# GATv2 edge pass: three VectorE steps issued over a whole group of 512 columns instead of in two halves

## What was changed

Each of the three steps becomes one instruction over 128 x 512 where there were two over 128 x 256. What they compute, the semaphores that they wait for and the increments that they give stay the same.

```diff
                     def weigh(v, m, of):
                         eng.wait_ge(used.sem, used.at(1) + m)
-                        weights = in_portion(alpha[:, :], v).rearrange("p s (h o) -> p s h o", o=1)
-                        for k in range(0, GROUP, GROUP // 2):
-                            part = slice(k * D, (k + GROUP // 2) * D)
-                            ins = eng.tensor_tensor(mix[:, v % MIXES, part].rearrange("p (k h d) -> p k h d", h=heads, d=dim),
-                                                    rows[:, of, v, part].rearrange("p (k h d) -> p k h d", h=heads, d=dim),
-                                                    weights[:, k:k + GROUP // 2, :, :].to_broadcast([P, GROUP // 2, heads, dim]), ALU.mult)
-                        ins.then_inc(mixed.sem, 1)
+                        eng.tensor_tensor(mix[:, v % MIXES, :].rearrange("p (k h d) -> p k h d", k=GROUP, h=heads),
+                                          rows[:, of, v, :].rearrange("p (k h d) -> p k h d", k=GROUP, h=heads),
+                                          in_portion(alpha[:, :], v).rearrange("p s (h o) -> p s h o", o=1).to_broadcast([P, GROUP, heads, dim]),
+                                          ALU.mult).then_inc(mixed.sem, 1)
...
                             eng.wait_ge(zed.sem, zed.at(2) + n)
-                            for half in (zz[:, 0:WIDE // 2], zz[:, WIDE // 2:WIDE]):
-                                ins = eng.scalar_tensor_tensor(out=half, in0=half, scalar=SLOPE, in1=half, op0=ALU.mult, op1=ALU.max)
-                            ins.then_inc(reduced.sem, 1)
+                            eng.scalar_tensor_tensor(out=zz, in0=zz, scalar=SLOPE, in1=zz, op0=ALU.mult, op1=ALU.max).then_inc(reduced.sem, 1)
...
-                            a = att[:, :].rearrange("p (o d) -> p o d", o=1).to_broadcast([P, GROUP // 2, D])
+                            a = att[:, :].rearrange("p (o d) -> p o d", o=1).to_broadcast([P, GROUP, D])
                             eng.wait_ge(reduced.sem, reduced.at(1) + n * 3)
-                            for k in range(0, GROUP, GROUP // 2):
-                                half = over_groups(zz)[:, k:k + GROUP // 2, :]
-                                ins = eng.tensor_tensor(half, half, a, ALU.mult)
-                            ins.then_inc(reduced.sem, 1)
+                            eng.tensor_tensor(over_groups(zz), over_groups(zz), a, ALU.mult).then_inc(reduced.sem, 1)
```

## What the kernel has to compute

```python
def _gatv2(x, Wl, bl, Wr, br, att, bias, src, dst, heads, outc, concat):
    n = x.shape[0]
    xl = (x @ Wl + bl).reshape(n, heads, outc)
    e_feat = jax.nn.leaky_relu(xl[src] + (x @ Wr + br).reshape(n, heads, outc)[dst], NEG_SLOPE)
    logits = jnp.einsum('ehc,hc->eh', e_feat, att)
    m = jax.ops.segment_max(logits, dst, num_segments=n)
    a = jnp.exp(logits - m[dst])
    denom = jax.ops.segment_sum(a, dst, num_segments=n)
    a = a / denom[dst]
    out = jax.ops.segment_sum(xl[src] * a[:, :, None], dst, num_segments=n)
    ...
# layers 1 and 2: heads=4, outc=32; layer 3: heads=1, outc=128
```

## Where the time went without the edit

| | |
|---|---|
| median of 3 runs | 6339.32 us (6336.57 to 6349.24) |
| the profiled execution | 6336.57 us, its span 6334.8 us |
| VectorE busy (DVE) | 4740.3 us, 75% |
| TensorE busy (PE) | 4503.7 us, 71% |
| GpSimd busy (POOL) | 3740.0 us, 59% |
| ScalarE busy (ACT) | 2700.9 us, 43% |
| GATv2 gathers, line 1624, all three layers | 2496, mean 977 ns each, shortest 940 ns |
| idle ahead of these gathers under "issue" | 741.8 us in 2434 gaps |
| VectorE's wait for gathered rows at line 1866 | layers 1 and 2: none shown; layer 3: 19.9 us in 15 waits |
| halves of 128 x 256, each x1248 | 1852: mean 421 ns; 1869: 421 ns; 1878: 426 ns |

### Profiler output for the unedited kernel

The page is one execution under the profiler, slowest core; times in us unless marked ns, Lnnn a source line. Parts: engine busy times, 40 slices in busy tenths (PEclk is TensorE's granted clock), DMA queues, the critical chain, the costliest instruction groups (busy, mean ns, idle before and its releaser), DMA issues. The chain is left out here.

```text
span 6334.8 us, 127623 instructions
## 1 busy us (share of the span) xinstructions
PE 4503.7 (71%) x25366; PEld 3485.1 (55%) x25375; DVE 4740.3 (75%) x10745; ACT 2700.9 (43%) x6587; POOL 3740.0 (59%) x3881
## 2 busy tenths in 40 slices
PE   0587887887488799577777747777766577777746
PEld 0466666665366555466656645555555466565623
DVE  3677777776766612888888879888887888888843
ACT  0244444444455300255555544455545355555530
POOL 1478888886133000677777647777773677777710
PEclk9778888888799899666666666566666666666668
DMA  1366666667244286333333213333321233333225
GB/s 49 90 181 188 179 179 174 183 179 175 74 134 134 67 283 209 88 87 92 91 91 87 81 51 88 87 92 91 90 83 40 82 82 84 85 85 85 74 93 179
DMA packets 577626, 723.59 MB, mean 114 GB/s; under 512 B 89995, under 2 KB 424672, under 8 KB 576926
## 3 DMA queue, kind: packets, MB, share of 16 engines
q1 hardware_dynamic: 305030, 352.76, 18.3%
q0 software_dynamic: 123968, 277.70, 16.2%
q10 hardware_dynamic: 148056, 86.42, 5.1%
HBM read 595.96 MB, written 120.58 MB: 113 GB/s over the span
## 5 line engine op out<-in xcount | busy, mean ns | idle before, releaser
L1624 POOL DMA_INDIRECT rows<-scratch_gat,index x2496 | 2439.1, 977 | 1317.3 <-issue 741.8
L810 POOL DMA_INDIRECT rows<-scratch_kv,index_ring x832 | 1033.8, 1243 | 303.8 <-issue 248.9
L2010 PE MATMUL sums<-mix,vhot 128*128 128x128 f32 x4992 | 1091.7, 387 | 2.9 <-issue 0.3
L1955 PE MATMUL sums<-xr_part,hot_t 128*128 x7524 | 999.7, 284 | 92.4 <-DVE hot_t L1763 65.1
L2010 PEld LDWEIGHTS sums<-mix,vhot 128*128 128x128 f32 x4992 | 933.3, 279 | 51.2 <-issue 1.7
L1955 PEld LDWEIGHTS sums<-xr_part,hot_t 128*128 128x128 bf16 x7524 | 771.9, 125 | 284.1 <-issue 130.4
L1691 ACT ACTIVATE moved_sums<-sums x624 | 372.6, 597 | 1201.0 <-PE sums L2010 1077.6
L1681 ACT ACTIVATE vhot<-iota,edge_local 128x128 f32<-128x128 f32 x2496 | 788.9, 390 | 0.0
L1245 PE MATMUL sums<-at_hot,lo_hot 128*128 128x200 f32 x2496 | 688.3, 432 | 4.0
L1245 PEld LDWEIGHTS sums<-at_hot,lo_hot 128*128 128x128 f32 x2496 | 524.0, 241 | 66.8 <-issue 30.9
L2006 PE MATMUL sums<-zeros 128*128 128x8 bf16 x624 | 114.5, 183 | 574.8 <-ACT vhot L1685 271.1
(11 more groups left out here) (510 smaller groups left out, 6671.6 us busy)
## 6 DMA issues: line engine op xcount, KB each, us to landing
piece<-scratch_adj SPq DMA_DIRECT2D x90, 1280.0 KB, 6.1
local_ring<-scratch_local_rows SPq DMA_DIRECT2D x633, 128.0 KB
scratch_spool<-rows ACTq DMA_DIRECT2D x208, 256.0 KB, 2.9
vals<-scratch_spool SPq DMA_DIRECT2D x208, 256.0 KB, 2.6
scratch_adj<-stage SPq DMA_DIRECT2D x25, 1600.0 KB
rows<-scratch_gat,index POOLq DMA_INDIRECT x2496
local_ring<-scratch_local_rows ACTq DMA_DIRECT2D x211, 128.0 KB
mask<-scratch_masks SPq DMA_DIRECT2D x234, 80.1 KB
```

What stands on the lines that cost most here:

```text
L810: eng.indirect_dma_start(slots[:, s * width:(s + 1) * width], None, table, bass.IndirectOffsetOnAxis(ap=B.index_ring[:, s:s + 1], axis=0)) ...
L1624: eng.indirect_dma_start(rows[:, slot, q, k * D:(k + 1) * D], None, table, bass.IndirectOffsetOnAxis(ap=index[:, slot, s:s + 1], axis=0)). ...
L1955: ins = eng.matmul(B.ps[:, at + k * D:at + (k + 1) * D], hot_t[:, slot, k * P:(k + 1) * P], part[:, bass.ds(at_block, D)], start=(j == 0), ...
L2010: ins = eng.matmul(B.ps[:, bass.ds(of_block * D, D)], hot[:, v % MIXES, k * P:(k + 1) * P], mix[:, v % MIXES, k * D:(k + 1) * D], start=Fa ...
```

## Measured

Change in run time: +0.98%.

The changed kernel took 6403.15 us (6393.40 to 6404.46) against 6337.94 us before: 1.0098 times as long, 95% interval 1.0080 to 1.0115. It is slower, where 6284 us was predicted. Its profiled execution took 6403.56 us, with a span of 6401.5 us.

What follows compares the result with a forecast made beforehand. The prediction took the gathers as the floor under VectorE's 131 us saving: layers 1 and 2 give 23.5 and 35.9 us, 59 in all, less 4 for jitter, so 55 us off and 6284 us, range 6270 to 6312 us.

Steps and rivals of the forecast that it cites:

- The saving on VectorE: Three paired steps of each edge-pass group: joining halves saves about 0.21 us a group, 44 us a layer, 131 us in all.
- the gathers set a floor: Edge passes: with 4.0 us as least lag behind the gathers, layer 1 gives 23.5 us, layer 2 35.9, layer 3 about nothing.
- The 4 us that it took off for jitter: All three layers: VectorE now meets late gathers, which takes some 4 us off the gain, leaving 55 us.
- the gathers' own time: GpSimd's gathers in layer 2: 1.28 us each from start to start, not held back by VectorE.
- a constant 0.3 us between the gathers: GpSimd in the edge passes: only this gap separates gathers, read as a sign that VectorE doesn't hold them back.
- the sum of 59 us: Edge passes: what layers 1 and 2 can give before the gathers limit them, ahead of the deduction for jitter.
- The rival: Gathers in all layers: longer VectorE instructions add 33 ns each, 82 us, giving 6362 us; slower by over 0.2% had chance 0.06.

## Afterwards

### Why the prediction was wrong

**The main cause.** The change made the gathers longer, and the gathers set the pace of all three edge passes. GpSimd issues 832 indirect gathers a layer back to back. A gather that starts while VectorE is in an instruction with two SBUF inputs is held: it takes longer by what is left of that instruction, less about 0.13 us. The three steps that were joined (leaky ReLU, attention multiply, weighting into mix) all read two SBUF tensors, and as whole steps they last 0.69 us each where a half lasted 0.42. The mean gather went from 977 to 1025 ns, 2496 x 48 ns = 120 us, or 117.6 us by first and last starts. Of this VectorE's shorter lag behind the gathers gave 59.0 us back, and the kernel's median rose by 65 us (the ratio of the runs is 1.0098, 1.0080 to 1.0115).

In a kernel with the leaky step and the attention multiply as wide but reading one input from PSUM (it takes the maximum of 0.2 z and the gathered rows instead of the leaky ReLU), the gathers fell back to 971 ns, and meetings with these two steps cost 2 us instead of 136, while the weighting, left with two SBUF inputs, still cost 42 us. So it was shown and not only argued that the second SBUF input does it. It is also what the Trainium skill, SBUF — State Buffer, section "Who interferes with whom", states: a VectorE instruction with two SBUF inputs contends with a GpSimd instruction that reads SBUF. By that rule the holds sit on these three steps and not on the add and the reduce; the trace agrees, with 171 us extra in the three against 2 in the other two. The same section takes it, as an inference, that two-input steps don't stall the making of descriptors for a DMA; these indirect gathers, which GpSimd issues, were longer, 1.31 us against 0.94, and the measurement decides.

**The saving on VectorE was right.** Joining two halves was to save 0.07 us a pair, 131 us in all; the three steps' busy time fell by 131.9 us, and VectorE's as a whole by 122.5.

**That the gathers set a floor was right.** The prediction let layers 1 and 2 give only 23.5 and 35.9 us, until the last add of a group follows the last gather by 4.0 us, and layer 3 nothing. Measured were 23.3, 35.8 and -0.1 us, with lags of 4.2, 4.1 and 4.1 us. The 4 us that it took off for jitter did not show.

**The step that failed: the gathers' own time was taken as fixed.** The prediction saw a constant 0.3 us between the gathers and concluded that VectorE doesn't hold GpSimd back. The gap did stay constant; the hold is inside the gathers, whose mean was already 37 ns above the shortest. So the sum of 59 us held the 1.28 us from gather to gather constant. It grew to 1099.4 / 831 = 1.32 us in layer 1, 1.33 in layers 2 and 3. With the hold in the sum, +117.6 - 59.0 = 58.6 us would have come out, not -55.

**The rival was named, and priced and weighted too low.** It said that longer VectorE instructions hold GpSimd off, added 33 ns to the mean gather and gave 6362 us; the chance of any slower outcome was put at 0.06. The growth was 48 ns. The trace of before could have told: sorting its gathers by the VectorE step that ran just after they started puts 63 of 90 us beyond the shortest on the three steps to be joined and 2 us on the add and the reduce.

An estimate of the size: if gathers start evenly over an instruction of length L, the hold summed over it goes with (L - 0.13)^2 / 2. That is 0.157 us^2 whole, against 2 x 0.042 for two halves of 0.42, 1.9 times as much. Applied to 63 us it is about 117 us; measured were 171. The rest goes, at least in part, with the quicker pace of VectorE, which now waits for gathered rows (218.0 us at the add) and so meets the next gathers early in the leaky step: in 175 of 364 meetings 0.45 to 0.50 us of it were left, and a meeting cost 268 ns there, against 177 and 184 ns in the other two. When the three steps stayed whole but the add and the reduce were cut into halves, which gives VectorE 0.14 us more work a group, the gathers took 1009 ns, 16 ns less than in the changed kernel. So about a third of the growth goes with the pace; how much of it is phase alone stays open.

### What to carry to other kernels

Where GpSimd issues gathers and they set the pace, the length of each VectorE instruction with two SBUF inputs is a cost to them. Cutting the leaky step back in two cost VectorE 0.07 us a pair and took its hold from 98 to 31 us; with that one step in halves and the other two whole, the kernel took 0.9969 times the time of the kernel before, the fastest here that computes the same. Keep short the steps that have two SBUF inputs, or put one operand in PSUM where it is there already. And when an engine gets faster, check that its partner, which limits the stage, doesn't share something with it. To find such a hold, sort the slow instructions by what the other engine ran when they started; a mean over the median (977 against 944 ns) is the first sign, and a constant gap between instructions doesn't rule it out.

### What the runs showed of the hardware

- A gather held by an instruction with two SBUF inputs waits for the end of that instruction, not for a moment's share: in the changed kernel, for all 656 gathers that started at least 0.05 us into a joined step with over 0.15 us left, the extra time was what was left less 0.116 to 0.132 us, up to 0.52 us. Gathers that started within 0.04 us after the step's start (108), or up to 0.13 us ahead of it (91), were not held.
- The other way round little is lost: the joined steps took 693 to 695 ns in the mean and 767 at most, the leaky step and the multiply with one SBUF input 699 and 691 ns in the mean.
- Between two back-to-back halves the gather gets in: of 514 gathers before that started at least 0.05 us into a half with over 0.15 us left, none was longer by over 0.25 us, although the second half followed the first at once.
- An instruction that reads one tensor from SBUF (and a value for each partition) can hold a gather too: the one-hot compare (128x512 bf16, 0.35 us) held 50 of 77 in the changed kernel, 5 us in all.
